# Two groups of routing operations of VectorE moved to later slots of the attention phase

### Which function is being tuned?

```python
gate = xn @ wg_W + wg_b + (genre_embed @ gg_W + gg_b)
gate_w = jax.nn.softmax(gate, axis=-1)
topk_w, topk_i = jax.lax.top_k(gate_w, TOP_K)          # TOP_K = 2 of 8 experts
cw = jnp.sum(jax.nn.one_hot(topk_i, E, dtype=x.dtype) * topk_w[..., None], axis=-2)
...
return jnp.einsum('bseh,bse->bsh', out_e, cw)
```

### What does the change do?

The first choice (`largest(0, gw)`, five operations) is issued in slot 15 and no longer in slot 13. The second choice (seven operations: one that masks the first, five of `largest(1, gw2)`, and the sum `chosen`) is issued in slot 1 of the next step, for the same sequence, and no longer in slot 15. The operations themselves are the same.

```diff
                     gchain.then(v.tensor_tensor(gw[:, :, :], gw[:, :, :], g1[:, :, :].to_broadcast(wide), ALU.mult))
+                if stage == 2:
                     largest(0, gw)
-                if stage == 2:
+                    assert gchain.k == GATED_OPS
+                if stage == 3:
+                    gchain.begin(dve, r.n)
+                    gchain.k = GATED_OPS
                     gchain.then(v.scalar_tensor_tensor(gw2[:, :, :], oh[:, 0, :, :], -4.0, gw[:, :, :], ALU.mult, ALU.add))
                     largest(1, gw2)
                     gchain.end()
...
                     if h == 15 and i.has(-2):
                         route(i.at(-2), 2)
+                    if h == 1 and i.has(-3):
+                        route(i.at(-3), 3)
...
+GATED_OPS = 9
```

### Where does the old version spend its time?

One profiled execution on the slowest core, in us unless ns is written; L12 is line 12 of the kernel. 1 busy time (PEld: TensorE's weight loads), 2 busy tenths in 40 slices (PEclk: granted clock), 3 DMA queues, 4 the chain that ended last, 5 costly groups with the idle time before them and its releaser, 6 DMA issues.

```text
span 1797.2 us, 31034 instructions
## 1 busy us (share of the span) xinstructions
PE 1633.5 (91%) x9842; PEld 1262.5 (70%) x9843; DVE 835.3 (46%) x1935; ACT 800.0 (45%) x1577; POOL 505.9 (28%) x829
## 2 busy tenths in 40 slices
PE   5789889999839999999999997899989999999998
PEld 4456656666528888888888874677767777777766
DVE  5568778887750000000000235556556555665543
ACT  3456656666622222222222225555545555555431
POOL 1235545555540000000000214344424433332000
PEclk7889999999979999999999997999999999999999
DMA  6555545555541222121221344333323333332100
GB/s 163 166 158 145 125 128 126 140 142 127 173 156 59 85 85 85 41 85 41 85 85 41 112 112 122 77 81 85 84 73 86 83 84 85 80 97 63 34 10 14
DMA packets 132651, 171.55 MB, mean 95 GB/s; under 512 B 15360, under 2 KB 108576, under 8 KB 131760
## 3 DMA queue, kind: packets, MB, share of 16 engines
q1 hardware_dynamic: 109728, 118.92, 25.8%
q0 software_dynamic: 12736, 41.43, 6.9%
q10 hardware_dynamic: 10064, 9.70, 1.6%
HBM read 108.37 MB, written 57.43 MB: 92 GB/s over the span
## 4 chain that ended last, share of the span: by engine, by line
PE 72%; DVE 6%; issue 6%; DMA 4%; ACT 3%; SPq 1%; POOL 1%; ACTq 0%; DVEq 0%; POOLq 0%
PE ps L1110 14%; PE ps L1162 11%; PE ps L1123 7%; PE ps L1096 6%; PE ps L1242 6%; PE ps L799 6%; PE ps L921 5%; PE ps L897 4%; PE ps L907 4%; PE ps L936 2%; PE ps L1222 2%; PE ps L956 2%; DMA oT<-oT 1%; DVE mx L1646 1%; ACT Qst L1330 1%
## 5 line engine op out<-in xcount | busy, mean ns | idle before, releaser
L1646 DVE TENSOR_REDUCE mx<-ps 128x2 f32<-128x512 f32 x512 | 350.1, 690 | 170.7 <-PE ps L897 146.1
L1325 ACT ACTIVATE pr<-ps 128x512 f32<-128x512 f32 x512 | 299.7, 598 | 140.0 <-PE ps L907 122.2
L1162 PE MATMUL ps<-xnT,ew 128*128 128x256 f32 x1024 | 248.2, 387 | 23.0 <-issue 14.2
L1110 PE MATMUL ps<-hid,ew 128*128 128x256 f32 x1152 | 255.5, 380 | 2.0 <-ACT hid L1415 1.9
L1835 DVE TENSOR_TENSOR ey<-ps,eb 128x512 f32<-128x512 f32 x36 | 24.9, 692 | 473.0 <-PE ps L1123 473.0
L897 PE MATMUL ps<-Kst,Qst 96*128 96x256 bf16 x1024 | 202.5, 281 | 44.8 <-DVE mx L1646 23.7
L1110 PEld LDWEIGHTS ps<-hid,ew 128*128 128x128 f32 x1152 | 216.0, 190 | 31.9 <-ACT hid L1415 3.9
L1162 PEld LDWEIGHTS ps<-xnT,ew 128*128 128x128 f32 x1024 | 186.1, 191 | 62.0 <-issue 25.0
L907 PE MATMUL ps<-Qst,Kst 120*128 120x256 bf16 x1024 | 199.6, 277 | 17.3 <-ACT pr L1325 15.7
L897 PEld LDWEIGHTS ps<-Kst,Qst 96*128 96x128 bf16 x1024 | 87.7, 99 | 132.5 <-DVE mx L1646 46.4
L1415 ACT ACTIVATE hid<-ps,c 128x256 f32<-128x256 f32 x144 | 59.5, 472 | 205.0 <-PE ps L1096 192.5
(11 more groups left out here) (262 smaller groups left out, 2196.1 us busy)
## 6 DMA issues: line engine op xcount, KB each, us to landing
qk_parts<-parts SPq DMA_DIRECT2D x64, 384.0 KB, 3.0
Kst<-qk_parts SPq DMA_DIRECT2D x64, 192.0 KB
Qst<-qk_parts SPq DMA_DIRECT2D x64, 192.0 KB
ex<-expert_in SPq DMA_DIRECT2D x37, 256.0 KB, 2.7
expert_out<-ey ACTq DMA_DIRECT2D x36, 256.0 KB, 2.2
Kst<-qk_parts SPq DMA_DIRECT2D x64, 128.0 KB
Qst<-qk_parts SPq DMA_DIRECT2D x64, 128.0 KB
ew<-in_W POOLq DMA_DIRECT2D x16, 512.0 KB, 5.9
```

What stands on the lines that cost most here:

```text
L1110: last = mm(bank(2 + m, 0), w2[:, k, m * P:m * P + P], hid[:, 0, k, :], start=k == 0, stop=k == MB - 1)
L1162: last = mm(bank(b, u), Wgu[:, k, lo:lo + P], n2T[:, k, :], start=k == 0, stop=k == KB - 1)
L1325: go(pr[:, h % 8, :, :].rearrange("p a s -> p (a s)"), bank(T_BANK + h % 2), ACT.Exp, scale=SCALE).then_inc(a.exp_done, 1)
L1646: v.reduce_max(mx[:, :, h], two(S_BANK + h % 2), axis=AX).then_inc(a.s_max, 1)
```

### How fast was the old version?

| | before |
|---|---|
| median of three runs | 1798.46 us (1798.28 to 1805.43) |
| the profiled execution's own time | 1799.75 us |
| its span | 1797.2 us |
| TensorE busy (matmuls) | 1633.5 us, 91% |
| VectorE busy | 835.3 us, 46% |
| ScalarE busy | 800.0 us, 45% |
| GpSimd busy | 505.9 us, 28% |
| mean granted TensorE clock | 0.968 |

### Faster or slower?

The edit hardly moved the run time (-0.47%).

The changed kernel takes 1790.65 us (median of six runs, 1787.97 to 1792.75) against 1798.37 us (1797.67 to 1805.43): the ratio is 0.9953, with a 95% interval of 0.994 to 0.9967, or 7.7 us less.

A forecast was written before the change was run, and what follows sets the result against it. TensorE was taken to bound the first phase's step of about 27 us, with small stalls; 0.54 + 0.2 = 0.74 us a step over 12.5 steps gives 9.2 us, so 1789.3 us, range 1786.5 to 1795.0.

The forecast's parts named there:

- Five operations out of the stretch end the stall: End of slot 15: about 1.0 us less VectorE work lets head_max and V's eviction finish ahead of TensorE's own pace.
- 0.74 us a step, in 12.5 steps: Stall between steps: 0.54 us before the scores plus 0.2 us before the K projection, 9.2 us in all.
- If only the wait of the scores went, 6.7 us would be gained: Fallback at slot 0: only the scores' wait goes, 12.5 x 0.54 us, giving 1791.7 us.
- The second choice in slot 1 costs nothing: Slot 1: seven operations, about 1.5 us, fit where VectorE idles 1.48 us before head_max of slot 2.
- a later transfer of oT: Slot 2's head_max, held up, delays oT for the output projection: 0.5 us net in 13 steps, 1805 us; slower at 0.04.
- Seven or five operations in slot 15 make no difference: Slot 15: five operations there instead of seven cost nothing.
- the one long wait of 3.8 us: First phase: one of the ten end-of-step stalls in 270 us, taken to be of another kind.

The follow-up runs named there:

- the first pair of traces: One trace each of the kernel before and the changed kernel, nothing else changed; medians of their runs 1798.37 us and 1790.65 us.
- the second pair: Both kernels unchanged and traced once more, one run each on two different chips: 1800.21 us for the one before, 1786.8 us for the changed one.

### Why was the prediction right, and where its steps missed?

**The main cause.** The kernel became 7.7 us faster (ratio 0.9953, 0.994 to 0.9967) because the first choice (the five operations that find a row's best expert) no longer stands in VectorE's queue ahead of the eviction of V, which the K projection of the next step waits for. With the first choice alone moved, to slot 15, the eleven regular steps (a step is one sequence of the first phase; regular are those in which the loop over the steps doesn't turn, without the last) took 290.2 us together, against 299.4 and 298.9 us in two traces before, and the kernel 1790.03 us, as fast as with both moves within the intervals. With the first choice in slot 14 in front of the eviction, and the second in slot 1 as in the change, they took 298.9 us and the kernel 1797.05 us, no faster than before (0.9997, 0.9984 to 1.0009).

**The forecast** was 1789.3 us with a range of 1786.5 to 1795.0; 1790.65 us lies in it. It called a gain above 0.5% a little likelier than one below; the measured 0.47% has an interval that spans the bound. That the time came so near is in part luck: the gain of a step was larger than forecast and came in fewer steps, the turn of the loop gave a gain that was not foreseen, and a part of the first phase's gain did not reach the kernel's time.

**Five operations out of the stretch end the stall.** Right. Before, TensorE idled 0.54 us ahead of the scores of slot 0, and its K projection began at 209.88, behind an eviction that ended at 209.82. After, both idle times are gone: the eviction ends 2.55 us behind the start of the step's other projection and the K projection begins at 2.71 us.

**0.74 us a step, in 12.5 steps.** The term was undersized and the count too high. From the step's other projection to the K projection, across the stall, it was 3.63 us before and is 2.71 us after, 0.92 us less. The prediction took TensorE to be free 0.54 us before the scores; but after the change the scores follow those before them at 0.22 us, which brings them 0.70 us forward. The eleven regular steps kept 9.1 us of it in the first pair of traces and 9.3 us in the second, 0.82 and 0.85 each. The last step with scores kept nothing in the first pair (28.96 us both times), as TensorE's wait for GpSimd's maxima there grew from 3.5 to 4.4 us; in the second pair it fell from 31.18 to 28.70 us.

**If only the wait of the scores went, 6.7 us would be gained.** Wrong. This held the two releases for two prices that add. With the wait of the scores taken away and the eviction left as late as before (the first choice in slot 14, in front of it), the projection waited 0.76 us a time, and the regular steps were no shorter than before. A stall with two releasers in a row is priced by the last.

**The second choice in slot 1 costs nothing.** Right for TensorE, though not by the sum. Its seven operations were taken for 1.5 us in an idle time of 1.48 us; they took from 207.48 to 209.82, 2.34 us, since one of them lasted 1.11 us instead of 0.17. The head_max (the maxima of the rows of the scores) of slot 2 began at once behind them, and no scores waited for it in the regular steps. The loss that the prediction feared by this way, a later transfer of oT, did not come: from 130 to 400 us TensorE waited 1.6 us for oT before and 1.2 us after.

**Seven or five operations in slot 15 make no difference.** Wrong. The prediction set aside the one long wait of 3.8 us as of another kind, and there the difference lies: at the turn of the loop, where its body of four steps begins for the second time. The step with the turn took 33.10 and 31.59 us before, and 29.67 and 30.19 us after. With the second choice alone moved out of slot 15 it took 27.18 us, and the kernel 1794.69 us (0.9976, 0.9965 to 0.9987), although its regular steps were practically unchanged at 27.02 us. So the second move has a gain of its own that the prediction did not see. Behind the first choice, which now stands in the same slot, part of it is lost again, and that it adds to the first move in the kernel's time is not shown.

The wait at the turn can be paid twice. Behind the 3.8 us of idle time in the kernel before, TensorE's granted clock was 0.50, the lower of its two levels (1.2 of 2.4 GHz), from 245.31 to 248.31 us, and the K projection there took 3.62 us instead of 1.99. With the second choice alone moved there is no such wait and the clock stays at 1.00; TensorE is busy for 24.95 us of that step, against 27.35 us before. In the second trace of the changed kernel the clock stays at 1.00 in spite of a wait of 2.4 us.

**What stays open.** The first phase became 12.5 and 13.2 us shorter in two pairs of traces, the median of the runs 7.7 us (5.9 to 10.8 by the interval). With the second choice alone moved, the first phase was 8.1 us shorter and the median 3.6 us. So it isn't shown that the gain at the turn reaches the end of the kernel in full. The pairs of spans differ by 8.4 and 13.2 us, the second pair on two different chips. In the first pair the difference is a wait for the load of Qst in the third phase, 3.0 us before and 9.0 us after, but that wait was 6.7 and 4.9 us in the second pair. Whether the change lengthens it on average, two traces of each kernel can't tell.

### What carries over to other kernels?

When an engine issues in order, look at what stands behind a group of small operations: here five of them, 1.0 us on an engine that is busy for less than half of the span, held up the release of a bank for the busiest engine once a step. Where two releases follow one another on that engine, price the stall by the later one. Look by itself at the step in which a loop turns: an operation that is free in the regular step may not be free there.

### What was unexpected of the hardware?

**At the turn of a loop VectorE can idle for microseconds, and longer with a group of small operations last in the body.** VectorE's timelines at the turn, first before, then after, then with only the second choice moved; in brackets the idle time:

```profile
244.36 2.09 DVE L1646 TENSOR_REDUCE mx<-ps 128x2 f32<-128x512 f32 x3 [5.54 <-issue]
```

```profile
236.75 1.29 DVE L1646 TENSOR_REDUCE mx<-ps 128x2 f32<-128x512 f32 x2 [4.66 <-issue]
```

```profile
239.02 1.29 DVE L1646 TENSOR_REDUCE mx<-ps 128x2 f32<-128x512 f32 x2 [1.50 <-issue]
```

Seven, five and no routing operations stood behind the last head_max of the body, and VectorE idled 5.54, 4.66 and 1.50 us for nothing that the profile shows; second traces of the first two have 5.29 and 4.57 us. The idle time doesn't simply grow with their number: with twelve (only the first choice moved) it was 5.52 us, and with none there but the first choice in slot 14, in front of the eviction, 2.74 us. The Trainium skill, "Runtime: NRT & Kernel Launch", section "Instruction fetch mechanics", says that a taken branch to a target outside the fetched window stalls the engine for a fetch. The traces agree so far as such an idle time stands at the turn, 5.54 us, and VectorE has none over 2.5 us elsewhere from 120 to 480 us. They also show, in all seven traces, a DMA transfer of instructions that ends 1.6 to 1.9 us before VectorE goes on: in the kernel before at 242.48 us, within the idle time, and with only the second choice moved at 237.45 us, while VectorE was still at its last head_max. That fits a fetch, but the trace doesn't say for which engine the transfer was, and why it comes later behind small operations was not tried.

**A small VectorE operation can last as long as one of GpSimd.** The timelines of both engines in slot 1 after the change, VectorE first:

```profile
208.30 0.17 DVE L1684 TENSOR_REDUCE g<-gt 128x2 f32<-128x16 f32 x1
208.51 1.11 DVE L1685 TENSOR_TENSOR oh<-gt,g 128x16 f32<-128x16 f32 x1
```

```profile
208.43 1.16 POOL L652 TENSOR_TENSOR parts<-rest,parts 128x512 bf16<-128x512 f32 x1 [1.83 <-ACT rest L1300]
```

The comparison of gt and g, 0.17 us elsewhere, began 0.08 us behind the operation of GpSimd and ended 0.03 us after it (209.62 and 209.59). The same happened eleven times from 120 to 480 us, with 0.86 to 1.14 us, 9.9 us more in all. The Trainium skill, "SBUF — State Buffer", section "Who interferes with whom", says that a VectorE instruction with two SBUF inputs contends with a GpSimd instruction that reads SBUF, and that such contention is an exclusive lock. The trace agrees: each time the comparison ended 0.02 to 0.03 us behind GpSimd's operation, and the one reduction, with one input, that lay wholly within such an operation (128.73 to 128.90 us, within 128.61 to 129.77) kept its 0.17 us. In this kernel that lengthening, about 0.9 us a step, made no scores wait in the regular steps, as the idle time ahead of the head_max of slot 2 took it up.
